# Products of probabilities and values, two key tiles at a time

## The edit

Slots 0 and 1 are weighed together behind the scores of slot 2, slots 2 and 3 behind those of slot 4, and so on through all 540 slots; the last two follow at the end. Buffers, banks and the other engines' programs stay as they were.

```diff
@@ -68,6 +68,7 @@
 SLOTS = QC * KT
 NPB = 4
 NSB = 3
+WB = 2
@@ -1296,7 +1297,8 @@
-                def weigh(n, m):
+                def weigh(slot):
+                    n, m = slot // SLOTS, slot % SLOTS
                     c, t = m // KT, m % KT
 
                     pe.wait_ge(exped, n * (2 * SLOTS) + 2 * m + 2)
@@ -1336,17 +1338,18 @@
                         for g in after:
                             guest(g)
 
-                        if m >= 1:
-                            weigh(n, m - 1)
-                        elif n:
-                            weigh(n - 1, SLOTS - 1)
+                        slot = n * SLOTS + m
+                        if slot and slot % WB == 0:
+                            for due in range(slot - WB, slot):
+                                weigh(due)
 
 
                 pe.wait_ge(hot_set, 2)
                 pe.wait_ge(ones_set, 1)
                 for n in range(NP):
                     pair(n)
-                weigh(LAST, SLOTS - 1)
+                for due in range(NP * SLOTS - WB, NP * SLOTS):
+                    weigh(due)
                 guest(END[0])
```

## What the kernel has to compute

```python
q, k, v = (qkv[0], qkv[1], qkv[2])
attn = jnp.einsum('bqc,bkc->bqk', q * scale, k)
...
attn = (attn.reshape(B * nh, h, w, h, w) + rel_h[:, :, :, :, None] + rel_w[:, :, :, None, :]).reshape(B * nh, S, S)
attn = jax.nn.softmax(attn, axis=-1)
out = (attn @ v).reshape(B, nh, h, w, hd)
...
x = x + _L0_conv_ref(_gn(x), ...)
x = x + _L1_conv_ref(_gn(x), ...)
```

## The kernel as it stood

| what | value |
|---|---|
| time, median of 3 runs | 2063.21 us |
| time of the profiled execution | 2062.99 us |
| its span, slowest core (all cores) | 2060.3 us (2049.4 to 2060.3) |
| TensorE products, busy | 1911.6 us, 93% |
| TensorE weight loads, busy | 1224.4 us, 59% |
| VectorE, busy | 1491.8 us, 72% |
| ScalarE, busy | 770.4 us, 37% |
| probabilities times values (L1306) | 538.5 us busy, 2160 records |
| scores (L1333 and L1334) | 418.0 and 405.1 us busy, 1080 records each |
| raw scores for the maxima (L1231) | 323.8 us busy, 1080 records |

### Its profile

How to read it: one execution, slowest core, us unless ns; L and a number is a source line. 1 busy time by engine, 2 the same in 40 slices (tenths; PEclk the granted TensorE clock), 3 DMA queues, 4 the chain that set the end, 5 groups by cost and what they waited for, 6 DMA issues and landing times. The chain is left out here.

```text
span 2060.3 us, 29415 instructions; the slowest of 8 cores (2049.4 to 2060.3 us)
## 1 busy us (share of the span) xinstructions
PE 1911.6 (93%) x10734; PEld 1224.4 (59%) x10734; DVE 1491.8 (72%) x1789; ACT 770.4 (37%) x1471; POOL 231.1 (11%) x383
## 2 busy tenths in 40 slices
PE   2998989989928999999999999999999999999977
PEld 1877777889914545555555555555555554555657
DVE  5755655468827879888888887888888887665524
ACT  1444433100013434444444443444444444444431
POOL 0000000000011121212121211111111111111100
PEclk9999999999969999999999999999999999999988
DMA  5355566664275663534363535344353435332123
GB/s 175 126 158 144 144 158 172 196 134 93 70 156 125 154 126 90 144 98 105 94 161 79 128 87 130 101 119 99 97 136 93 101 86 151 100 95 57 35 56 106
DMA packets 191430, 241.01 MB, mean 117 GB/s; under 512 B 28435, under 2 KB 179575, under 8 KB 189063
## 3 DMA queue, kind: packets, MB, share of 16 engines
q1 hardware_dynamic: 161304, 197.33, 37.8%
q0 software_dynamic: 15104, 34.47, 6.7%
q10 hardware_dynamic: 14880, 7.35, 1.4%
HBM read 170.77 MB, written 68.27 MB: 116 GB/s over the span
## 5 line engine op out<-in xcount | busy, mean ns | idle before, releaser
L1417 ACT ACTIVATE attend_prob<-attend_s 128x480 f32<-128x480 f32 (+1 forms) x1080 | 540.9, 552 | 765.6 <-PE attend_s L1334 765.3
L1452 DVE TENSOR_REDUCE attend_part_max<-attend_guest 128x1 f32<-128x768 f32 x540 | 507.8, 954 | 163.2 <-PE attend_guest L1231 162.3
L1484 DVE TENSOR_TENSOR attend_prob_sum<-attend_prob_sum,attend_prob 128x960 f32<-128x960 f32 (+1 forms) x480 | 536.7, 1118 | 40.4 <-ACT attend_prob L1417 38.0
L1306 PE MATMUL attend_sum<-attend_prob,attend_v 128*64 128x480 f32 (+1 forms) x2160 | 538.5, 577 | 0.0
L1333 PE MATMUL attend_s<-attend_q_block,attend_k_block 128*128 128x480 f32 (+1 forms) x1080 | 418.0, 387 | 53.5 <-DMA attend_v<-v_scratch 32.3
L1334 PE MATMUL attend_s<-attend_q_block,attend_k_block 113*128 113x480 f32 (+1 forms) x1080 | 405.1, 375 | 0.0
L1231 PEld LDWEIGHTS attend_guest<-attend_ka,attend_qa 128*128 128x128 f32 x1080 | 169.4, 189 | 326.3 <-DVE attend_part_max L1452 207.3
L1231 PE MATMUL attend_guest<-attend_ka,attend_qa 128*128 128x384 f32 x1080 | 323.8, 381 | 0.0
L1333 PEld LDWEIGHTS attend_s<-attend_q_block,attend_k_block 128*128 128x128 f32 x1080 | 205.1, 190 | 149.6 <-issue 95.9
L1334 PEld LDWEIGHTS attend_s<-attend_q_block,attend_k_block 113*128 113x128 f32 x1080 | 206.2, 191 | 13.4
L1306 PEld LDWEIGHTS attend_sum<-attend_prob,attend_v 128*64 128x64 f32 x2160 | 109.1, 135 | 164.2 <-issue 128.4
(11 more groups left out here) (149 smaller groups left out, 1279.8 us busy)
## 6 DMA issues: line engine op xcount, KB each, us to landing
attend_q_block<-row_logits_scratch SPq DMA_DIRECT2D x720, 30.0 KB
attend_k_block<-k_split_scratch SPq DMA_DIRECT2D x108, 192.0 KB, 3.9
attend_q_block<-q_split_scratch SPq DMA_DIRECT2D x48, 360.0 KB
q_split_scratch<-prepare_qk_split SPq DMA_DIRECT2D x24, 480.0 KB, 3.7
k_split_scratch<-prepare_qk_split SPq DMA_DIRECT2D x48, 240.0 KB, 3.8
attend_q_block<-q_split_scratch SPq DMA_DIRECT2D x48, 240.0 KB
row_logits_scratch<-prepare_row_split SPq DMA_DIRECT2D x72, 144.0 KB, 3.1
column_logits_scratch<-prepare_column_split SPq DMA_DIRECT2D x12, 864.0 KB, 9.8
```

The source lines that it names most:

```text
L1306: mm = nc.tensor.matmul(psO[s * D:(s + 1) * D, 0:QN[c]], v[:, key_tile(t), s * D:(s + 1) * D], prob[:, (n * SLOTS + m) % NPB, s, 0:QN[c]], ...
L1417: nc.scalar.activation(prob[:, (n * SLOTS + m) % NPB, s, 0:QN[c]], psS[(2 * m + s) % NSB][:, 0:QN[c]], ACT.Exp).then_inc(exped, 1)
L1452: nc.vector.tensor_reduce(part_max[:, half, t, j:j + 1], psG[g][:, :, 0:HN], mybir.AxisListType.XY, ALU.max).then_inc(guest_read, 1)
L1484: nc.vector.tensor_tensor(sums, sums, prob[:, buf, :, 0:QN[c]], ALU.add).then_inc(added, 1)
```

## Measured

The edit saved 3.2% of the run time.

The changed kernel is faster: its time is 0.968 of the kernel before, with an interval of 0.961 to 0.975. The profiled execution took 2000.74 us where that of before took 2062.99, so 62 us came off. The forecast was 1983, in a range of 1962 to 2018. (In some executions cores ran at a lower granted clock; the ratios leave out those that this made clearly longer.)

A forecast was written before the change was run, and what follows sets the result against it. The prediction took TensorE to bound the kernel in the attention. From 2063 us, 95 us of saved trips came off and 15 us for bank waits and row loads came back, giving 1983 us, range 1962 to 2018.

The forecast's parts named there:

- The main cause: TensorE in the attention: the change halves its switches between 128-wide and 64-wide products, 0.35 us each, removing no product.
- That TensorE sets the pace: Attention, 900 to 1100 us: TensorE's products fill all 200.00 us at full clock, VectorE has 173.53, ScalarE 86.17.
- The sum of 270 x 0.35 = 95 us: TensorE's path in the attention: 270 of 540 trips in and out go, at 0.35 us each, saving 95 us.
- What comes back: 15 us: Attention slots: units waiting for VectorE's two banks and less time for row loads together give back 15 us.
- The way to the other side: Attention row loads: late every second slot, 0.5 us wait in each of 270, giving 2103 us; chance of slower 0.03.

## Review

### Why the forecast held in its range, and what was too small in it

**The main cause.** The kernel is faster because TensorE goes from 128-column products to 64-column ones and back half as often. It pays about 0.35 us for each such trip, with one product inside or two. Before the change a trip enclosed the product of one slot, 480 queries wide, and with one unit behind it (two products of raw scores) 1.72 us passed from scores to scores; after it a trip encloses two and 2.52 us pass, so that the second costs 0.80 instead of 1.15. There were 540 trips and there are 270. With TensorE alone in a kernel, the trip cost 0.37 us for float32 products of 64 columns, 0.33 for bfloat16 ones of 64 columns, and about 0.02 or nothing for products of 128 columns in either format. With the products two slots late but still single, the kernel took 1.004 of the time before: the trips, not the lag, are what counts.

The Trainium skill says of the array: "TensorEngine Tiling (Array Packing)", section "Key Properties", states that changing the tiling mode, not just the tile, drains TensorE. The trace agrees in that the weight load of the first narrow product began only 0.30 us after the start of the scores ahead, behind their 0.22 us of streaming, while a load between scores starts with the product ahead. Whether the array was empty by then it can't show, as the ends of products in it are modelled.

**That TensorE sets the pace.** This held. Its products filled 200.00 us of the stretch from 900 to 1100 us before, and 196.42 after, each on the slowest core.

**The sum of 270 x 0.35 = 95 us.** The number of trips and the kind of cost were right; the sum was some 9 us too large. The 0.35 was read where a single unit stands behind the product, and it doesn't hold for every slot: with two units in a slot without a product, the pair of slots gains some 0.1 less. Added up over all slots at their median times, 86 us come off (an estimate from the two traces). Two measured gains come near to that: core 4, the fastest after the change, went from 2050.1 to 1968.4 us, 82 less, and without the row loads in both kernels the median of cores 4 to 7 fell by 84.

**What comes back: 15 us.** This is the step that was too small. On the slowest core 95 - 62 = 33 us came back. The prediction named late row loads and units waiting for VectorE, and gave 15 us to both together. As far as the trace lists waits, VectorE cost nearly nothing: those for its maxima come to 0.2 us at most on any core. On core 1, the slowest after the change, the waits for loads alone grew by 15.0 us, and half of that the prediction didn't name: row logits went from 24.0 to 31.4 us, the values from 30.4 to 38.0. Two more things were not in the term. One is the sum above, too large by 9. The other is the clock: after a wait of 2.54 us for a row load, two products of 384 queries took 2.60 us instead of 1.51. Over the whole attention core 1 lost some 3 us more to the lower clock than before (14.5 to 17.75), and core 5, the next slowest, 8.5 (8.75 to 17.25). That makes 27 of the 33 us on core 1; the other 6 stay open.

The cores were hit unequally, and the slowest counts: their spans lay 10.9 us apart before (2049.4 to 2060.3) and 30.6 apart after (1968.4 to 1999.0; 19.5 in an execution of 1998.89 us, core 1 again the slowest). On core 4 the waits for loads grew by 7.1 us and the loss to the clock fell by 2. With the row loads left out of both kernels the gain on the median of cores 4 to 7 was 84 us in place of 69, so some 15 us hang on these loads there.

**The way to the other side.** Row loads late in every second slot by 0.5 us would have made the kernel slower. They did come late more often, 22 times in place of 9 on core 1, but not in every second slot, of which there are 270.

### What to carry to other kernels

Products that use half the array's columns should stand together: in a program whose other products use all 128 columns, each group of narrow ones cost about 0.35 us here beyond its streaming, so count the groups, not the products. A step that already stands joined somewhere in the trace (here a sum ahead of a product) gives the price of joining without a trial. That price holds for the slots it was read from, so count the kinds of slots too. Where the engine that sets the pace is made faster, add new waits for loads, on the core that is hit hardest (here 15.0 us on core 1 and 7.1 on core 4), and allow for some half clock behind them.

### What the runs showed of the hardware

These figures come from the kernel with TensorE's products alone, in one execution. Two float32 products of 64 columns, one for each half of the array, took 0.790 us together at 480 queries, and a single float32 product of 128 columns took 0.805: the halves work side by side. In bfloat16 the figures were 0.198 and 0.195, a quarter. All 8 cores ran these products without a pause, and the granted clock was 1.00 on each of them in every stretch from 16 to 641 us.
